# Graph network on one core: blocks of h and of the reaction's sums 64 columns apart, one register load per unit, an operand of the reaction made by ScalarE

**Profiler page.** The page is one execution under the profiler, slowest core; times in us unless marked ns, Lnnn a source line. Parts: engine busy times, 40 slices in busy tenths (PEclk is TensorE's granted clock), DMA queues, the critical chain, the costliest instruction groups (busy, mean ns, idle before and its releaser), DMA issues.

```text
span 6227.9 us, 79202 instructions
## 1 busy us (share of the span) xinstructions
PE 4099.9 (66%) x24589; PEld 2748.5 (44%) x24589; DVE 4948.9 (79%) x7870; ACT 2436.9 (39%) x3724; POOL 2107.3 (34%) x1922
## 2 busy tenths in 40 slices
PE   2633333336776888888888855549998999766665
PEld 1422222223334333333333322228887888755555
DVE  8577777774433999999999988988884777499998
ACT  1167777782111233323333221226664666411111
POOL 3677777720001555555555545620000000000000
PEclk6555555557885888888888877779997999755555
DMA  1111111120000111111111111126552222133332
GB/s 40 29 47 29 27 28 27 30 71 2 1 1 12 45 47 47 43 47 47 47 46 44 46 28 27 27 79 176 177 179 76 90 90 92 57 127 129 134 128 95
DMA packets 202993, 391.54 MB, mean 63 GB/s; under 512 B 72643, under 2 KB 117334, under 8 KB 202095
## 3 DMA queue, kind: packets, MB, share of 16 engines
q1 hardware_dynamic: 140895, 364.98, 18.2%
q0 software_dynamic: 61712, 21.50, 2.9%
HBM read 267.74 MB, written 125.06 MB: 63 GB/s over the span
## 4 chain that ended last, share of the span: by engine, by line
PE 39%; DVE 27%; issue 18%; POOL 12%; ACT 3%; DMA 1%; DVEq 0%; SPq 0%; ACTq 0%; POOLq 0%
POOL sorted_d L658 12%; PE ps L1057 10%; PE ps L1027 8%; DVE arena L1725 5%; PE ps L857 5%; PE ps L917 4%; PE ps L1094 3%; PE ps L1003 3%; DVE arena L1747 2%; DVE arena L1736 2%; DVE arena L1597 2%; DVE arena L1754 2%; PE ps L790 1%; DVE arena L1763 1%; DVE arena L1737 1%
## 5 line engine op out<-in xcount | busy, mean ns | idle before, releaser
L668 POOL DMA_INDIRECT arena<-h_tab,arena x808 | 888.8, 1100 | 1364.4 <-DMA h_tab<-nodes 682.4
L917 PE MATMUL ps<-arena,ident 128*128 128x512 f32 x1616 | 910.9, 713 | 108.4 <-DVE arena L1754 108.4
L658 POOL DMA_INDIRECT sorted_d<-arena x808 | 861.1, 1066 | 303.3 <-issue 255.4
L1307 ACT CAST arena<-arena 128x2560 f32<-128x2560 bf16 x150 | 725.5, 4837 | 420.9 <-DVE arena L1866 420.9
L1057 PE MATMUL ps<-arena 128*128 128x128 f32 x6000 | 785.0, 288 | 9.2 <-issue 1.6
L1027 PE MATMUL ps<-arena 128*128 x6000 | 550.1, 205 | 290.7 <-issue 232.5
L1057 PEld LDWEIGHTS ps<-arena 128*128 128x128 f32 x6000 | 730.5, 200 | 23.8 <-issue 13.8
L1597 DVE TENSOR_TENSOR arena<-arena,ps 128x128 f32 x1500 | 429.1, 286 | 246.3 <-PE ps L828 81.0
L1027 PEld LDWEIGHTS ps<-arena 128*128 128x128 bf16 x6000 | 431.5, 105 | 422.8 <-issue 332.2
L1725 DVE TENSOR_TENSOR arena<-ps,arena 128x1024 f32<-128x1024 f32 (+1 forms) x504 | 574.1, 1187 | 32.1 <-PE ps L898 16.7
L828 PE MATMUL ps<-arena 128*128 128x128 bf16 x1500 | 229.0, 308 | 504.2 <-DVE arena L1576 441.7
(11 more groups left out here) (378 smaller groups left out, 6616.1 us busy)
## 6 DMA issues: line engine op xcount, KB each, us to landing
arena<-rows_d SPq DMA_DIRECT2D x150, 640.0 KB, 5.1
arena<-onehots_d SPq DMA_DIRECT2D x150, 640.0 KB, 3.9
onehots_d<-arena SPq DMA_DIRECT2D x75, 640.0 KB
comb_d<-arena SPq DMA_DIRECT2D x101, 384.0 KB, 2.8
feat_d<-nodes SPq DMA_DIRECT2D x101, 200.0 KB
arena<-feat_d SPq DMA_DIRECT2D x101, 200.0 KB
arena<-h_tab,arena POOLq DMA_INDIRECT x983, 2.7
sorted_d<-arena POOLq DMA_INDIRECT x808
```

The costliest lines, as they stand in the source:

```text
L658: g.indirect_dma_start(sorted_d, bass.IndirectOffsetOnAxis(idx[:, c:c + 1], axis=0), rec[:, s, t, :], None).then_inc(S(f"scattered{t % 2}" ...
L668: g.indirect_dma_start(hsrc[:, t % 3, s, :], None, h_tab[0], bass.IndirectOffsetOnAxis(from_i[:, c:c + 1], axis=0)).then_inc(S(f"hsrc_in{t ...
L917: mm = pe.matmul(ps[:, 4, :], ident[:, :], terms[:, t % 2, slot, :], start=slot == 0, stop=slot == SLOTS - 1)
L1307: a.copy(ohe[:, n % 2, :, :], ohe_b[:, n % 2, :, :].rearrange("p e c -> p c e")).then_inc(S("ohe_widened"), 1)
```

**Old kernel.**

| what | us |
|---|---|
| time before, median of 3 runs | 6228.81 (6227.32 to 6232.15) |
| the profiled execution's own time | 6229.83 |
| its span in the profile | 6227.9 |
| TensorE matmul busy | 4099.9 (66%) |
| DVE busy | 4948.9 (79%) |
| ACT busy | 2436.9 (39%) |
| POOL busy | 2107.3 (34%) |

**Reference program.**

```python
def _L2_gnn_ref(embed, W1, root1, b1, W2, root2, b2, edge_index, edge_type):
    def rgcn_conv(x, src, dst, edge_type, W, root, bias):
        x_src = x[src]
        msg = jnp.zeros((src.shape[0], W.shape[2]), x.dtype)
        for r in range(NUM_RELATIONS):
            msg = msg + jnp.where((edge_type == r)[:, None], x_src @ W[r], jnp.zeros((), x.dtype))
        cnt = jnp.zeros((num_nodes, NUM_RELATIONS), x.dtype).at[dst, edge_type].add(1.0)
        norm = 1.0 / jnp.maximum(cnt[dst, edge_type], 1.0)
        agg = jax.ops.segment_sum(msg * norm[:, None], dst, num_segments=num_nodes)
        return agg + x @ root + bias
    h = rgcn_conv(embed, src, dst, edge_type, W1, root1, b1)
    h = jax.nn.relu(h)
    h = rgcn_conv(h, src, dst, edge_type, W2, root2, b2)
    return jax.nn.log_softmax(h, axis=1)

def _L3_gnn_ref(x, edge_src, edge_dst, edge_vals):
    B, K, C, D, E, H = (0.1, 5.0, 1.0, 5.0, 0.9, 0.1)
    f = B + x * (1.0 - x / K) * (x / C - 1.0)
    xi = x[edge_src]
    xj = x[edge_dst]
    msg = edge_vals[:, None] * xi * xj / (D + E_ * xi + H * xj)
    f = f + jax.ops.segment_sum(msg, edge_src, num_segments=n)
    return f

# in reference(): the four layers, the last two of them
h = jnp.maximum(_layernorm(x, axis=-1), 0.0)
x = x + _L2_gnn_ref(h, ..., edge_index, edge_type_8)
h = jnp.maximum(_layernorm(x, axis=-1), 0.0)
x = x + _L3_gnn_ref(h, src, dst, edge_weight)
```

**Change tried.** The blocks of `h3` now begin 64 columns apart instead of 48, and so do the blocks of the reaction's sums, which take four PSUM banks of 8 blocks instead of three of 10. So one register with a multiple of 64 serves as the offset of a gather and of a reaction's sum, and twice its value as the offset of a relation's sum (128 columns per block). The 20 source offsets and the 5 destination offsets of a unit lie side by side in one row and are loaded by one call; in the relation layers the call for the next unit stands before the last two sums of a unit, and in the reaction the sums use the registers of the gathers one unit earlier. In the reaction ScalarE computes 0.1*xj + 5 in place of DVE, which does its two products in the meantime.

```diff
--- before.py
+++ after.py
@@ -46,6 +46,7 @@
 
 
 KS = 6 * CH + 4
+HCOLS = 64
 UTURNS = 5
 UCH = UTURNS * GRP
 UNITS = TURNS // UTURNS
@@ -113,8 +114,8 @@
 
         sorted_d = dram("sorted_d", [P * NCH + T, 4])
         ends_d = dram("ends_d", [BLOCKS * BLOCKS])
-        tab_d = dram("tab_d", [3, NCH], I32)
-        turn_d = dram("turn_d", [3, TURNS], I32)
+        tab_d = dram("tab_d", [2, NCH], I32)
+        turn_d = dram("turn_d", [2, TURNS], I32)
 
         src8_d = dram("src8_d", [TILES * P, SLOTS], I32)
         dst8_d = dram("dst8_d", [TILES * P, SLOTS], I32)
@@ -339,12 +340,9 @@
         recs = lay([NCH, 4])
         srcT = lay([3, UCH * P], BF16)
         ohsT = lay([2, UCH * P], BF16)
-        h3 = lay([BLOCKS, 3 * CH], BF16)
+        h3 = lay([BLOCKS, HCOLS], BF16)
         hres = lay([BLOCKS, CH])
-        b48_row = lay([NCH], I32)
-        b16_row = lay([NCH], I32)
-        d128_row = lay([TURNS], I32)
-        d48_row = lay([TURNS], I32)
+        unit_cells = lay([UNITS, UCH + UTURNS], I32)
         rel_at = lay.at
         ohe = lay([2, UCH, P])
         spread = lay([2, UCH, HID])
@@ -372,8 +370,8 @@
         jv = lay([TPP])
         ends_cmp = lay([TPP, BLOCKS * BLOCKS])
         cellD = lay([2, TPP])
-        tabf = lay([6, TPP])
-        tabi = lay([6, TPP], I32)
+        tabf = lay([4, TPP])
+        tabi = lay([4, TPP], I32)
 
         cw = lay([NWIN])
         ohw = lay([NWIN])
@@ -462,11 +460,11 @@
                 sp.dma_start(wm[0:CH, q * ATT:(q + 1) * ATT], w).then_inc(S("wm_in"), 16)
                 sp.dma_start(wm[CH:CH + 1, q * ATT:(q + 1) * ATT], b.rearrange("(a c) -> a c", a=1)).then_inc(S("wm_in"), 16)
             sp.wait_ge(*VAT("tab_made"))
-            for k in range(3):
+            for k in range(2):
                 sp.dma_start(tab_d[k, :].rearrange("(p c) -> p c", p=125), tabi[0:125, k, :]).then_inc(S("tab_out"), 16)
                 sp.dma_start(turn_d[k, :].rearrange("(p c) -> p c", p=125),
-                             tabi[0:125, 3 + k, :].rearrange("p (c g) -> p c g", g=GRP)[:, :, 0]).then_inc(S("tab_out"), 16)
-            sp.wait_ge(S("tab_out"), 16 * 6)
+                             tabi[0:125, 2 + k, :].rearrange("p (c g) -> p c g", g=GRP)[:, :, 0]).then_inc(S("tab_out"), 16)
+            sp.wait_ge(S("tab_out"), 16 * 4)
             sp.wait_ge(*VAT("from_made"))
             sp.dma_start(from_d, edge_from_i).then_inc(S("from_out"), 16)
             sp.wait_ge(*VAT("wparts_made"))
@@ -594,8 +592,9 @@
             for k in range(2):
                 sp.wait_ge(S(f"row_out{k}"), 32 * ((TURNS // WTURNS + 1 - k) // 2))
             sp.dma_start(recs.rearrange("p j k -> p (j k)"), grid).then_inc(S("recs_in"), 16)
-            for row, table in ((b48_row, tab_d[1:2, :]), (b16_row, tab_d[2:3, :]), (d128_row, turn_d[1:2, :]), (d48_row, turn_d[2:3, :])):
-                sp.dma_start(row[0:1, :], table).then_inc(S("rel_rows_in"), 16)
+
+            sp.dma_start(unit_cells[0:1, :, 0:UCH], tab_d[1:2, :].rearrange("a (u c) -> a u c", c=UCH)).then_inc(S("rel_rows_in"), 16)
+            sp.dma_start(unit_cells[0:1, :, UCH:], turn_d[1:2, :].rearrange("a (u c) -> a u c", c=UTURNS)).then_inc(S("rel_rows_in"), 16)
 
             def load_row(k, to, u, n, used, lag, sem):
                 if n >= 3:
@@ -1017,10 +1016,14 @@
             sum_group(BLOCKS - 1)
 
 
-            def registers(row, at, n, top):
-                return nc.values_load_multi_w_load_instructions(
-                    row[0:1, at:at + n], engines=[ENG.PE], min_val=0, max_val=top,
+            pe.wait_ge(S("rel_rows_in"), 32)
+
+            def registers(u):
+
+                both = nc.values_load_multi_w_load_instructions(
+                    unit_cells[0:1, u, :], engines=[ENG.PE], min_val=0, max_val=(BLOCKS - 1) * HCOLS,
                     skip_runtime_bounds_check_because="the table holds block numbers that the DVE clamps to the last block")[1]
+                return both[0:UCH], both[UCH:]
 
             def gather(half, bank, rowsT, cols):
                 for c in range(half * SPLIT, (half + 1) * SPLIT):
@@ -1029,18 +1032,16 @@
                 return mm
 
             pe.wait_ge(S("merged"), BLOCKS)
-            pe.wait_ge(S("rel_rows_in"), 64)
             acc = ps[:, 0:7, :].rearrange("p k c -> p (k c)")
             for l in range(2):
                 pe.wait_ge(S("h3_made"), l + 1)
                 for b in range(BLOCKS):
                     pe.matmul(acc[:, b * P:(b + 1) * P], zero_b[:, :], ident_b[:, :], start=True, stop=False, skip_group_check=True)
+                cols, to = registers(0)
                 for u in range(UNITS + 1):
                     n = l * UNITS + u
-                    if u < UNITS:
-                        cols = registers(b48_row, u * UCH, UCH, (BLOCKS - 1) * 3 * CH)
-                    if u:
-                        to = registers(d128_row, (u - 1) * UTURNS, UTURNS, (BLOCKS - 1) * P)
+                    if u == 0:
+                        later, towards = registers(1)
                     for half in range(2):
                         if u < UNITS:
                             if l == 0:
@@ -1054,25 +1055,29 @@
                             pe.wait_ge(S("spread_made"), 2 * (n - 1) + half + 1)
                             pe.wait_ge(S("ohe_widened"), n)
                             for c in range(half * SPLIT, (half + 1) * SPLIT):
-                                mm = pe.matmul(acc[:, bass.ds(to[c // GRP], P)], ohe[:, (n - 1) % 2, c, :], spread[:, (n - 1) % 2, c, :],
+                                mm = pe.matmul(acc[:, bass.ds(into[c // GRP] * 2, P)], ohe[:, (n - 1) % 2, c, :], spread[:, (n - 1) % 2, c, :],
                                                start=False, stop=False, skip_group_check=True)
+                                if c == UCH - 3 and u + 1 < UNITS:
+                                    later, towards = registers(u + 1)
                             if half:
                                 mm.then_inc(S("unit_summed"), 1)
+                    into = to
+                    cols, to = later, towards
                 dense(hid2, HID, small[f"w{l + 1}"][:, :], small[f"b{l + 1}"], CH, (S("rel_in"), l + 1))
                 dense(hs, CH, small[f"r{l + 1}"][:, :], None, CH, (S("rel_in"), l + 1))
                 pe.wait_ge(S("dense_out"), 5 * dense_count[0])
 
 
             pe.wait_ge(S("h3_made"), 3)
-            for k in range(3):
+            for k in range(4):
                 for b in range(4):
                     pe.matmul(ps[:, 4 + k, b * P:(b + 1) * P], zero_b[:, :], ident_b[:, :], start=True, stop=False, skip_group_check=True)
-            sums3 = ps[:, 4:7, :].rearrange("p k c -> p (k c)")
+            sums3 = ps[:, 4:8, :].rearrange("p k c -> p (k c)")
             for u in range(UNITS + 1):
                 if u < UNITS:
                     n = 2 * UNITS + u
-                    cols = registers(b48_row, u * UCH, UCH, (BLOCKS - 1) * 3 * CH)
-                    at = registers(d48_row, u * UTURNS, UTURNS, (BLOCKS - 1) * 3 * CH)
+                    to = cols if u else None
+                    cols, at = registers(u)
                     pe.wait_ge(S(f"srcT_in{n % 3}"), 16 * (n // 3 + 1))
                     if u:
                         pe.wait_ge(S("parts_added"), 4 * u - 2)
@@ -1087,7 +1092,8 @@
                     mm.then_inc(S("gathered"), 1)
                 if u:
                     n = 2 * UNITS + u - 1
-                    to = registers(b16_row, (u - 1) * UCH, UCH, 2 * 512 + (BLOCKS - 1 - 2 * SPLIT) * 3 * CH)
+                    if u == UNITS:
+                        to = cols
                     pe.wait_ge(S("rest_made"), 3 * u)
                     pe.wait_ge(S("ohe_made"), n + 1)
                     for c in range(UCH):
@@ -1320,6 +1326,8 @@
                     act.wait_ge(S("gathered"), 4 * UNITS + 2 * u + k + 1)
                     a.copy(got[:, u % 2, k, :, :].rearrange("p (h c) o -> p h c o", h=2), three_parts(k)[:, :, :, 0, :]) \
                      .then_inc(S("rows3_copied"), 1)
+                act.wait_ge(S("parts_added"), 4 * u + 4)
+                a.activation(react[:, 0, :, :], got[:, u % 2, 1, :, :], ACT.Copy, scale=0.1, bias=5.0).then_inc(S("rows3_copied"), 1)
                 if u >= 2:
                     act.wait_ge(S("unit_summed"), 2 * UNITS + u - 1)
                 for k in range(2):
@@ -1478,14 +1486,10 @@
             v.tensor_scalar(cellD[:, 0, :], cellD[:, 0, :], float(B * B - 1), None, ALU.min)
             step(v.tensor_scalar(cellD[:, 1, :], cellD[:, 1, :], float(B - 1), None, ALU.min))
             step(v.scalar_tensor_tensor(jv, cellD[:, 1, :], -float(B), cellD[:, 0, :], ALU.mult, ALU.add))
-            for k, (what, by) in enumerate(((jv, AROW), (jv, 3 * CH), (jv, 3 * CH), (cellD[:, 1, :], REL),
-                                            (cellD[:, 1, :], P), (cellD[:, 1, :], 3 * CH))):
```

(26 more changed lines are left out.)

**Outcome.** New time over old: 1.1081, so slower.

The change made the kernel slower: 6903.35 us median (6902.06 to 6905.4) against 6230.11 us, a ratio of 1.1081, 95% interval [1.1068, 1.1095]. That is 673 us more. The profiled execution has a span of 6901.9 us.

A forecast was written before the change was run, and what follows sets the result against it. TensorE's issue and sequencer were taken to limit the reaction and second layer, with DVE next in the reaction. Gains of 60, 45 and 26 us, less under 3 for four banks, made 130: 6100 us, range 6045 to 6170.

The forecast's parts named there:

- The failed step: Reaction and layers: one load dropped, two joined; 1.2 to 2.5 us off a reaction unit, 0.6 and 0.35 off layer units.
- loading costs by the register: Register loads priced per register, not per load: the two layers gain nothing, about 6168 us; no chance of its own given.
- The slower case: Layers: register doubling and the load ahead of the last two sums cost 1.2 us per unit, 6350 us; slower 0.04.
- DVE sets the pace as forecast: Reaction: with a load dropped, TensorE's unit shrinks and DVE becomes the bound at 9.5 us per unit, 60 us gained.
- the forecast gain of 71 us: Relation layers: 0.6 us per unit in the second (45 us), 0.35 in the first (26 us), with one joined, early load.
- ScalarE's part: Reaction: the scale-and-shift leaves DVE, some 0.2 us per unit, and ACT's copy fits beside two DVE products.

**Why the prediction was wrong.**

The prediction said 6100 us, with both relation layers and the reaction faster than before. The changed kernel took 6903.35 us, 673 us more than the kernel before. The two layers lost 569 us and the reaction 97.

- **The cause of the loss: where a row of registers begins.** The change packs a unit's 25 offsets in rows of 25 words. A register load of TensorE's sequencer that begins at a multiple of 16 bytes costs 1.90 us of issue for 25 registers, any other 5.93 us, and with 100 bytes per row three units in four have the long one. The same kernel with its rows padded to 28 words, so that each begins at a multiple of 16 bytes, took 6082.21 us, so the misplaced rows cost 821 us. The kernel before, with its tables moved by 4 bytes and nothing else, went from 6229 to 7639 us. With the rows of the changed kernel moved by one word, the one short load in four moved from unit 72 to unit 71. A row at a multiple of 8 bytes but not of 16 (units 2, 6, 10) has the long load too. The prices agree with reads of four words where the load begins at a multiple of 16 bytes and of one word elsewhere, 0.22 us per read: 3 reads cost 0.66 us, 15 cost 3.35, 18 cost 4.02. How the sequencer reads is inferred from these sums; that the address decides is shown. The Trainium skill (page "SBUF — State Buffer", section "Specifications (TRN2)") gives SBUF cachelines of 16 bytes and a penalty for each cross to a new line. The boundary agrees with these traces, but crossings do not explain the price: a row of 25 words touches seven such lines wherever it begins, and its load shows 1.90 us or 5.93. The page "Runtime: NRT & Kernel Launch" of the Trainium skill, section "Instruction fetch mechanics", puts register loads (it speaks of those from HBM) at about 200 ns per register, even in bulk. The loads here, from on-chip memory, come near that figure when misplaced (5.93 us for 25, 0.24 each) and not at a multiple of 16 bytes (1.90 us, 0.08 each), where the measurement decides.
- **The failed step.** The prediction took 1.2 to 2.5 us out of TensorE's unit in the reaction, and 0.6 and 0.35 us out of a unit of the layers, for dropping one load and joining two. It priced a load by the load or by the register, from the 2.73 us in front of a gather, and never asked at which address each begins. Instead TensorE's 3.94 us of issue per unit of the reaction became 5.93 in three units of four, and the layers lost 3.8 us per unit (569.2 in 150). The trace of before held the answer: 2.69, 2.69, 2.69, 2.03 us in front of the gathers, over and over, for the same 20 + 5 registers. I read one unit (10.30 us; the mean is 10.19) and multiplied by 75.
- **The rival "loading costs by the register", about 6168 us, was no better.** The number of registers stayed at 25 and the cost of loading them went from 2.7 to 5.93 us.
- **The slower case had the right place, but neither the cause nor the size.** It took the load ahead of the last two sums, and the doubling of the register for each relation sum, at 1.2 us per unit together. With aligned rows, moving that load behind the last sum gave 18.6 us in all, 0.12 us per unit. The doubling was not tried alone. It adds five register multiplies to a unit of the layers, and no cost of it shows: the layers take 1061.6 us with it, aligned rows and the load behind the last sum, and 1076.4 us without it in the kernel before with all its loads aligned.
- **The reaction: DVE sets the pace as forecast once the rows are aligned, but not because a load was dropped.** I expected TensorE to leave the path and DVE to set 9.5 us per unit. With rows of 28 words the unit is 9.51 us (703.7 us over 74 steps), 50.6 us less in all where 60 was forecast. But the kernel before, with only its rows of 5 offsets spread to 8 words and all three loads kept, already has its sums wait for DVE, at 9.74 us per unit: 33 of the 51 us come from the placement, 17 from ScalarE. As the change stands, a unit takes 12.2 us from its sums to the next three times in four, TensorE being busy or loading all the time, and 9.4 us once.
- **The layers: the forecast gain of 71 us had the wrong source.** It was to come from joining the loads and making them early. With aligned rows, joining gives about 12 us in the whole kernel, making them early loses 18.6. What gave the layers 104 us in the padded kernel is that the small load of 5 no longer begins off the boundary: the kernel before with only these rows spread to 8 words took 6090.84 us, 140 less, 106 of them in the layers. Of these, 70 us are idle time in front of the gathers and 36 us shorter sums, whose granted clock went from 0.96 to 1.00.
- **That the padded kernel's 6082 us lies near the forecast 6100 is luck.** Aligned against aligned, the whole change is worth some 9 us at most (6082.21 against 6090.84; the intervals of their ratios to the kernel before overlap), not 130. The rest is placement, which the prediction did not have.
- **ScalarE's part is what was forecast, 0.2 us per unit.** The reaction takes 721.0 us in the kernel before with aligned loads, where DVE scales and shifts, and 703.7 us in the padded kernel, where ScalarE does: 17 us, 0.23 per unit.
- **The clock made the loss larger.** Where TensorE stood still for some 4 us in a load of the second layer, the next full ten sums took up to 4.63 us instead of 2.49: its granted clock was at the 2.4 GHz level (1.00) before the stop and at 1.2 (0.50) for those sums. Over a long stretch of the second layer the mean granted clock was 0.96 before and 0.81 after. Between the changed kernel and the one with rows of 28 words the two layers differ by 673 us. The relation sums have 516 us less idle time in front of them (558.8 against 42.6) and are busy for 211 us less (992.2 against 781.3); the gathers of the layers take 36 us of that back (203.3 us busy and 19.3 idle against 246.1 and 12.3), and 18 us are left open. So of the layers' part somewhat under a third is the clock. In the reaction the granted clock is 0.50 in both kernels.

**What to carry to other kernels.**

A row of values that a sequencer loads into registers should begin at a multiple of 16 bytes: pad the row, don't pack it. In a loop, look at the "issue" time of several iterations in a row before multiplying one; here a cycle of four iterations with the same instructions was the mark of an address. A stop of some 4 us on a TensorE that was at 2.4 GHz was paid twice here, once as the stop and once as the slower matmuls behind it. And compare a change that moves data with a kernel before that has the same placement: otherwise the placement passes for the change.

**What the hardware showed that was not expected.**

- 4 bytes of offset in a table of registers cost 1410 us in 7639: 3.35 us for each load of 20 registers (4.55 us of issue instead of 1.21).
- A second load by itself is cheap: 20 + 5 registers in two aligned loads had 2.03 us of issue, 25 in one had 1.90 us.
- After a stop of 4.25 us ten relation sums took 4.63 us against 2.49 us in the same stage of the same trace.
- Shorter stops cost clock too: with 0.78 us of issue in a layer's unit the granted clock was 0.96, and with the small load aligned 1.00, which shortened the sums by 36 us in 785.
